# A graph layer with windowed sums: where in TensorE's step the sums over receivers stand

### What does this kernel compute?

```python
h = jnp.maximum(_layernorm(x, axis=-1), 0.0)                    # x: 12500 x 128
rel_inputs = jnp.concatenate([h[src], h[dst], edge_attr_128], axis=-1)   # 200000 edges, dst sorted
rel_effects = relu(rel_inputs @ re_w1 + re_b1) @ re_w2 + re_b2  # 384 -> 256 -> 128
agg_effects = segment_sum(rel_effects, dst, 12500)
effect_inputs = jnp.concatenate([h, agg_effects], axis=-1)
x = x + relu(effect_inputs @ ea_w1 + ea_b1) @ ea_w2 + ea_b2     # 256 -> 256 -> 128
```

### Which lines change?

TensorE's step keeps its four blocks and all its semaphore waits; the block of the sums moves from the end of the step to the place directly behind the transposes. No other engine's program changes.

```diff
@@ -1160,6 +1160,18 @@
                 def edge_step(u):
                     if u.back(-1).within(NU):
                         transpose_features(u.back(-1))
+                    w = u.back(3)
+                    if w.within(NU):
+                        g, at, b = w.group(PAIRS), w.k % PAIRS, w.k % 2
+                        pe.wait_ge(s.lo_ok, w.i + 1)
+                        pe.wait_ge(s.oh_ok, w.i + 1)
+                        if at == 0 and g.least(2):
+                            pe.wait_ge(s.win_ok, g.i - 1)
+                        for t in range(2):
+                            o = sums_bank[g.k % 2][:, 0:AW]
+                            nc.tensor.matmul(o, oh[:, b, t, :], hhi[:, b, t, :], start=(at == 0 and t == 0), stop=False)
+                            mm = nc.tensor.matmul(o, oh[:, b, t, :], hlo[:, b, t, :], start=False, stop=(at == PAIRS - 1 and t == 1))
+                        mm.then_inc(s.sums_ps, 1)
                     v = u.back(1)
                     if v.within(NU):
                         g, b = v.group(PAIRS), v.k % 2
@@ -1196,19 +1208,6 @@
                         else:
                             pe.wait_ge(s.Qlo_ok, g.i + 1)
                         make_Q(g.back(-1))
-                    w = u.back(3)
-                    if w.within(NU):
-                        g, at, b = w.group(PAIRS), w.k % PAIRS, w.k % 2
-                        pe.wait_ge(s.lo_ok, w.i + 1)
-                        pe.wait_ge(s.oh_ok, w.i + 1)
-                        if at == 0 and g.least(2):
-                            pe.wait_ge(s.win_ok, g.i - 1)
-                        for t in range(2):
-                            o = sums_bank[g.k % 2][:, 0:AW]
-                            nc.tensor.matmul(o, oh[:, b, t, :], hhi[:, b, t, :], start=(at == 0 and t == 0), stop=False)
-                            mm = nc.tensor.matmul(o, oh[:, b, t, :], hlo[:, b, t, :], start=False, stop=(at == PAIRS - 1 and t == 1))
-                        mm.then_inc(s.sums_ps, 1)
-
```

### What does the profiler show before the change?

One profiled execution on the slowest core, in us unless ns is written; L12 is line 12 of the kernel. 1 busy time (PEld: TensorE's weight loads), 2 busy tenths in 40 slices (PEclk: granted clock), 3 DMA queues, 4 the chain that ended last, 5 costly groups with the idle time before them and its releaser, 6 DMA issues.

```text
span 2081.0 us, 58915 instructions
## 1 busy us (share of the span) xinstructions
PE 2016.5 (97%) x15562; PEld 1878.8 (90%) x15562; DVE 1767.0 (85%) x4088; ACT 1536.2 (74%) x3784; POOL 1490.7 (72%) x1586
## 2 busy tenths in 40 slices
PE   5699999999999999999999999999999999999998
PEld 4599998899999999999999999999999999999997
DVE  8579998878888889788888897888888978888885
ACT  5577776677777777777777776777777767777774
POOL 7777777777777775677777756777777567777770
PEclk9899999999999999999999999999999999999998
DMA  9967777777777776677777766777777657777771
GB/s 275 300 212 223 234 218 212 215 212 226 230 230 230 227 229 190 199 229 227 227 226 227 227 201 204 230 227 227 226 227 227 203 184 229 229 230 223 230 233 60
DMA packets 274921, 458.64 MB, mean 220 GB/s; under 512 B 74768, under 2 KB 196750, under 8 KB 274814
## 3 DMA queue, kind: packets, MB, share of 16 engines
q1 hardware_dynamic: 199802, 256.19, 39.7%
q0 software_dynamic: 74144, 201.03, 33.7%
q10 hardware_dynamic: 868, 0.17, 0.1%
HBM read 399.04 MB, written 50.83 MB: 216 GB/s over the span
## 4 chain that ended last, share of the span: by engine, by line
PE 86%; DVE 5%; DMA 3%; issue 3%; POOL 1%; ACT 1%; SPq 1%; DVEq 0%; ACTq 0%; POOLq 0%
PE bank L1208 10%; PE bank L1175 9%; PE bank L1176 8%; PE bank L1179 8%; PE bank L1209 8%; PE bank L1178 8%; PE bank L1177 8%; PE bank L1152 7%; PE bank L1108 3%; PE bank L1107 2%; PE bank L1123 2%; PE bank L1140 2%; PE bank L1135 2%; PE bank L1136 2%; PE bank L1141 2%
## 5 line engine op out<-in xcount | busy, mean ns | idle before, releaser
L607 POOL DMA_INDIRECT area<-P_dram,idx x1498 | 1418.7, 947 | 517.9 <-issue 398.3
L753 ACT ACTIVATE hhi<-bank 128x512 fp32r<-128x512 f32 x784 | 471.8, 602 | 315.3 <-PE bank L1209 156.1
L983 DVE SCALAR_TENSOR_TENSOR hlo<-bank,hhi 128x512 fp32r<-128x512 f32 x784 | 537.5, 686 | 23.9 <-ACT hhi L753 18.7
L952 DVE TENSOR_TENSOR bank<-bank,area 128x512 f32<-128x512 f32 x749 | 518.2, 692 | 22.5 <-DMA area<-P_dram,idx 10.7
L1175 PE MATMUL bank<-whi,ehi 128*128 128x256 f32 x1568 | 511.2, 326 | 7.2 <-DVE hlo L983 7.1
L963 DVE TENSOR_TENSOR elo<-bank,ehi 128x256 fp32r<-128x256 f32 x784 | 328.5, 419 | 194.5 <-ACT ehi L747 180.8
L1208 PE MATMUL bank<-hhi,oh 128*128 128x258 f32 x1568 | 466.6, 319 | 0.0
L1179 PE MATMUL bank<-Qlo,ohT 128*128 128x256 f32 x1568 | 439.5, 280 | 0.0
L1176 PE MATMUL bank<-wlo,ehi 128*128 128x256 f32 x1568 | 439.1, 280 | 0.0
L1177 PE MATMUL bank<-whi,elo 128*128 128x256 f32 x1568 | 438.7, 280 | 0.0
L1178 PE MATMUL bank<-Qhi,ohT 128*128 128x256 f32 x1568 | 437.6, 279 | 0.0
(11 more groups left out here) (93 smaller groups left out, 2493.4 us busy)
## 6 DMA issues: line engine op xcount, KB each, us to landing
e_in<-in_edge_attr SPq DMA_DIRECT2D x112, 896.0 KB
row<-local_row_dram SPq DMA_DIRECT2D x112, 448.0 KB, 5.1
area<-P_dram,idx POOLq DMA_INDIRECT x1498
sums_dram<-zeros SPq DMA_DIRECT2D x116, 129.0 KB
win<-sums_dram SPq DMA_DIRECT2D x112, 129.0 KB
sums_dram<-win_out SPq DMA_DIRECT2D x112, 129.0 KB
P_dram<-area SPq DMA_DIRECT2D x25, 512.0 KB, 5.9
S_in<-sums_dram SPq DMA_DIRECT2D x98, 129.0 KB
```

Of the source, the lines that this page charges most:

```text
L607: nc.gpsimd.indirect_dma_start(out=P_in[:, b, t, :], out_offset=None, in_=P_dram[:, :], in_offset=bass.IndirectOffsetOnAxis(ap=idx[:, g.k ...
L753: nc.scalar.activation(hhi[:, v.k % 2, :, 0:HID], pre[v.k % 2], ACT.Relu).then_inc(s.hi_ok, 1)
L952: nc.vector.tensor_tensor(pre[b], pre[b], P_in[:, g.k % 2, 2 * at:2 * at + 2, :], ALU.add).then_inc(s.pre_ok, 1)
L983: nc.vector.scalar_tensor_tensor(hlo[:, b, :, 0:HID], pre[b], 0.0, hhi[:, b, :, 0:HID].bitcast(f32), ALU.max, ALU.subtract).then_inc(s.lo_ ...
```

### What were the times without the change?

| of the profiled execution | value |
|---|---|
| its own time | 2082.8 us |
| its span | 2081.0 us |
| PE (TensorE) busy | 2016.5 us, 97% |
| DVE (VectorE) busy | 1767.0 us, 85% |
| ACT (ScalarE) busy | 1536.2 us, 74% |
| POOL (GpSimd) busy | 1490.7 us, 72% |
| mean granted clock of TensorE | 0.991 |
| chain that ended last | PE 86%, DVE 5%, DMA 3%, issue 3% |
| PE's waits at line 1175 on `hlo` of line 983 | 7.1 us in 26 waits |
| PE's waits at line 1152 on `oh` of line 975 | 4.2 us in 5 waits |

### What did the forecast say?

TensorE, 97% busy, was taken to bound the main stage. New stalls of 6 to 17 us against at most some 7 us of present waits, with no gain from neighbours, gave 2091 us, range 2065 to 2112 us.

### Faster or slower?

Change in run time: +1.6%.

The kernel after takes 2118.18 us (median of 4 runs, 2117.45 to 2118.78) against 2085.58 us before: a ratio of 1.0159, 95% interval 1.0141 to 1.0176. It is 33 us slower. The profiled execution has a span of 2115.9 us (before: 2081.0) at a granted clock of 0.989 (before: 0.991), and the same 58915 instructions.

The account below looks back on a forecast made before the run.

Parts of the forecast that it names:

- some 0.117 us an instruction: TensorE's main-stage steps: 16 instructions take 1.88 us, four more 2.34 us; the sums take about 0.47 us wherever they stand.
- The chain counted: From a pair's ten passes through VectorE to the sums' wait for its low part: one block of sums (0.47 us) fewer.
- VectorE took from 1005.57 to 1007.79 us over it: VectorE's work on one pair before; passes needing it came about 0.14 us behind the 1008.31 transposes; slack 0.66 becomes 0.19 us.
- the new stall: TensorE's wait around the step without a node part: 0.05 to 0.15 us once or twice in each of 112 groups, 6 to 17 us.
- f32 work beside f32 work: Node part and transposes (f32) now adjacent on TensorE, likewise sums and ten passes (fp32r): no gain expected from fewer crossings.
- the rival of 51 us: If the f32-to-fp32r crossing is a real price, dropping 0.085 us in about 600 steps gives 51 us: 2034 us.
- ScalarE's earlier release of `hhi`: ScalarE's release of `hhi` comes earlier; claimed to buy nothing while TensorE is the bound.
- at most 7 us of present waits: TensorE's waits already in the kernel before: at most some 7 us, set against the 6 to 17 us of new stall.

### Why was the prediction wrong?

A group of edges is seven steps of TensorE, slots 0 to 6. At the end of slot 3 it makes Q for the next group; the sums wait for `hlo`, which VectorE makes.

The main cause: one block of sums (0.47 us) fewer lies between Q of the next group and the first pass in slot 5, which needs `hlo`. Q reaches `hlo` through ScalarE's order (the copy `Qhi` stands ahead of the copy `ehi`) and VectorE's (`elo`, which needs `ehi`, stands ahead of `hlo`). From the start of `Qhi` to the end of `hlo` that takes 2.04 us, and TensorE now has 1.90 us where it had 2.42. TensorE waits 0.19 us more in slot 5, and as VectorE stays late, 0.20 us more in slot 6: 0.39 us in a group, 44 us if all 112 groups were like the 78 averaged (an estimate). With ScalarE's `Qhi` moved behind `ehi` and `hhi`, and TensorE's new order kept, the kernel took 2070.57 us instead of 2118.18. With the sums put back to the step's end in slot 3 alone, behind Q, it took 2078.37 us.

Point by point:

- That TensorE bounds the main stage at some 0.117 us an instruction, so that only waits and neighbours can change the time: right. Slot 2, which has neither new waits nor one-row passes, went from 2330 to 2320 ns.
- That one block of sums less lies in front of the wait for `hlo`, and that this makes it slower: right in direction, but in part by luck. The chain counted was the one from the ten passes of a pair to their own `hlo`. With `Qhi` moved, that chain still has its block of sums less, and yet the gaps of slots 5 and 6 were 135 and 143 ns, where 137 is no wait, and the kernel was faster than before.
- The step that failed: "VectorE took from 1005.57 to 1007.79 us over it", 2.22 us, taken from one slot and used for the slots around the step without a node part. There VectorE takes 3.28 us, in the kernel before too (1009.91 to 1013.19), since `elo` stands 1.22 us behind a copy (`ehi`) that stands itself behind the copy of Q. The slack before was 0.38 us there (1013.19 to 1013.57), not 0.66. So the new stall, forecast at 0.05 to 0.15 us once or twice in a group, 6 to 17 us, was 0.19 and 0.20 us, 44 us. The chain of Q, which binds, was not counted at all, and the one from the ten passes does not bind: with the sums put directly behind the ten passes it has its full slack, and that kernel took 2122.49 us; with `Qhi` moved, `hlo` was done 1.02 us ahead of the sums in slot 5, where the prediction had put the slack at about zero.
- That f32 work beside f32 work gains nothing: right for ordinary node parts (slots 2, 5 and 6 hold no such gain), so the rival of 51 us was rightly put aside; wrong by a small size for slots 0 and 3, whose node part ends in one-row passes. Their steps are 0.11 us shorter and the gaps behind them 0.06 us longer, net 0.05 us twice in a group, 12 us by 112 groups (an estimate).
- That ScalarE's earlier release of `hhi`, which the earlier sums bring, buys nothing: no gain of it shows in the kernel after, but with `Qhi` late and the sums at the step's end VectorE waited 65.4 us for the sums before it could write `oh` (0.4 us in the kernel before). Between the two kernels with `Qhi` late, sums late and sums early (2081.52 and 2070.57 us, 11 us), both this and the point above count; no run separates them.
- That at most 7 us of present waits could be won back: too low. It was read from the passes' row, where waits hardly show; the gap of slot 6 alone held 84 ns in each group, 9 us.

The sum by groups is 50 us lost in slots 5 and 6 (44 of them in the gaps) and 14 us won in the others, by 112 groups (an estimate); measured, 33 us lost.

### What carries over to other kernels?

Before moving a block on the engine that bounds a periodic loop, list every chain that leaves this engine and comes back to it, for every slot of the period, and see which of them pass through the moved block's old place; the slack of an average slot says nothing of the slot with the odd job. A copy that nobody needs for some time should not stand at the head of an in-order engine's step: its wait is handed to all behind it, and moving it turned this change from 33 us slower into 15 us faster than before. Read stalls of TensorE from its weight loads and from starts, not from its busy share.

### What did the runs show of the hardware?

The waiting of TensorE was nearly invisible in the passes' rows. In the kernel after they name 5.2 us of waiting for `hlo`, the rows of the weight loads 57.5 us; by the starts, the gaps of two slots grew by 0.39 us in a group against the kernel before, 44 us in 112 such groups (an estimate).

Behind the f32 passes of 256 columns in slot 3 (lines 1107 and 1108) the next weight load comes only after a pause. The waits of weight loads behind line 1108 (total us, times, longest) in before and in after, where a few of other places are in the number:

```profile
PEld bank L1208 <- issue: 35.5, 107, 0.3
```

```profile
PEld bank L1152 <- issue: 44.0, 135, 0.9
```

That is 0.33 us each time in both kernels. The load of line 1108 itself waits as long behind line 1107, which has 128 rows (37.4 us in 112 waits), so it is not the single row that makes it. Behind the one-row passes of 128 columns at the end of slot 0 (line 1141) the pause is about 0.12 us in both kernels.

In these two slots, whose node part ends with one-row f32 passes, it matters who follows. With transposes in second place instead of the sums the slot is 0.11 us shorter, and the fp32r pass behind the transposes comes 0.06 us later. What in the array or its queue makes the difference stays open; no run separated the one-row passes from the slots they stand in.
